# Idle TensorE slots of a lead-in filled with unread matmuls, first scores drawn forward, masks and row powers moved

### What is the reference?

```python
# x: (6144, 128) f32, adj: (6144, 6144) int32 of 0 and 1, inp: (6144, 128) f32, weight: (128, 128) f32
scores = jnp.where(adj > 0, einsum('md,de,ne->mn', x, weight, inp), NEG_PAD)
atten = softmax(scores / 0.07, axis=1)
out = layernorm(x + atten @ inp)
```

### What was edited?

`keep_busy(count)` issues matmuls of 128x512 into `O`, which no one reads; they stand ahead of the turns and, four each, before the turns of steps -12, -8, -4 and 0. The first two score steps come between key turns 1 and 2. Late key pieces come four steps later. The first mask waits for two low parts of the keys and the second for four (before: none, and four for the third). The row powers of group 1 move from step -3 to step 13, its exact rows on GpSimd from tile 8 to tile 11, its turns to steps 21 and 25.

```diff
         def x_at(t):
-            g = (t + 31) // 48
-            return g if (t + 31) % 48 == 0 and 1 <= g < GROUPS else None
+            return next((g for g in range(1, GROUPS) if t == (48 * g - 31 if g > 1 else 21)), None)
...
         def rows_at(t):
-            g = (t + 51) // 48
-            return g if (t + 51) % 48 == 0 and 1 <= g < GROUPS else None
+            return next((g for g in range(1, GROUPS) if t == (48 * g - 51 if g > 1 else 13)), None)
 
         def late_k_at(t):
-            j = (t + LEAD_IN) // 4
+            j = (t + LEAD_IN - 4) // 4
             return K_EARLY + j if (t + LEAD_IN) % 4 == 0 and 0 <= j < KB - K_EARLY else None
...
-                if r == 8 and g + 1 < GROUPS:
+                if r == (8 if g else 11) and g + 1 < GROUPS:
                     even_rows(g + 1)
...
-                if n == 1:
+                if n == 0:
+                    pool.wait_ge(v_low, 2)
+                make_mask(2 * n)
+                if n == 0:
                     pool.wait_ge(v_low, K_EARLY)
-                make_mask(2 * n)
...
+            def keep_busy(count):
+
+                for _ in range(count):
+                    nc.tensor.matmul(O[:], ident16[:], qT[0][:, 0], start=True, stop=True)
+
...
+            pe.wait_ge(ident16_ready, 1)
+            pe.wait_ge(qhigh_set, 1)
+            keep_busy(6)
             turn_magnitudes(2)
+            keep_busy(3)
             spread_powers(2)
-            pe.wait_ge(ident16_ready, 1)
-            for j in range(K_EARLY):
-                turn_k(j)
+            keep_busy(6)
+            turn_k(0)
+            turn_k(1)
             for t in range(FIRST, LAST):
+                if t == FIRST + 2:
+                    turn_k(2)
+                    turn_k(3)
+                if FIRST + 4 < t <= 0 and t % 4 == 0:
+                    keep_busy(4)
...
             copy_k(1)
-            v_high_part(K_EARLY)
             copy_k(3)
...
                 dve.wait_ge(mask_ready, pair + 1)
+                if U == 1 and i >= 1:
+                    dve.wait_ge(v_low, 4 * (i - 1) + 2 * part + 2)
...
             copy_k(2)
-            v_low_part(K_EARLY)
```

More of the change, by code:

```diff
@@ L143, in x_at @@
         def x_at(t):
-            g = (t + 31) // 48
-            return g if (t + 31) % 48 == 0 and 1 <= g < GROUPS else None
+            return next((g for g in range(1, GROUPS) if t == (48 * g - 31 if g > 1 else 21)), None)
         def q_at(t):
-            g = (t + 23) // 48
-            return g if (t + 23) % 48 == 0 and 1 <= g < GROUPS else None
+            return next((g for g in range(1, GROUPS) if t == (48 * g - 23 if g > 1 else 25)), None)
         def rows_at(t):
-            g = (t + 51) // 48
-            return g if (t + 51) % 48 == 0 and 1 <= g < GROUPS else None
+            return next((g for g in range(1, GROUPS) if t == (48 * g - 51 if g > 1 else 13)), None)
         def late_k_at(t):
-            j = (t + LEAD_IN) // 4
+            j = (t + LEAD_IN - 4) // 4
             return K_EARLY + j if (t + LEAD_IN) % 4 == 0 and 0 <= j < KB - K_EARLY else None
```

### What does the profiler show before the change?

The page is one execution under the profiler, slowest core; times in us unless marked ns, Lnnn a source line. Parts: engine busy times, 40 slices in busy tenths (PEclk is TensorE's granted clock), DMA queues, the critical chain, the costliest instruction groups (busy, mean ns, idle before and its releaser), DMA issues.

```text
span 964.7 us, 15722 instructions
## 1 busy us (share of the span) xinstructions
PE 924.5 (96%) x4926; PEld 508.1 (53%) x4926; DVE 875.0 (91%) x1641; ACT 650.5 (67%) x827; POOL 709.8 (74%) x699
## 2 busy tenths in 40 slices
PE   2789999999999999999999999999999999999995
PEld 1345555555555555555555555555555555555553
DVE  6898899899899899999999999989989989989985
ACT  2676766667666776766776766777666766667772
POOL 2998676976877877877787787687697687787620
PEclk9989999999999999999999999999999999999998
DMA  9699999999999999999999999999999999999953
GB/s 296 195 231 252 264 264 265 237 251 260 237 257 269 242 272 251 253 260 269 258 257 258 259 271 247 253 258 271 268 238 252 268 246 273 264 239 260 201 95 66
DMA packets 360131, 237.03 MB, mean 246 GB/s; under 512 B 304624, under 2 KB 323184, under 8 KB 360048
## 3 DMA queue, kind: packets, MB, share of 16 engines
q1 hardware_dynamic: 360048, 236.03, 101.3%
HBM read 157.35 MB, written 3.15 MB: 166 GB/s over the span
## 4 chain that ended last, share of the span: by engine, by line
PE 77%; DVE 13%; issue 7%; ACT 2%; DMA 0%; DVEq 0%; POOL 0%; POOLq 0%; ACTq 0%; SPq 0%
PE O L429 11%; PE O L431 11%; PE O L430 11%; PE S L411 10%; PE S L413 10%; PE S L412 10%; PE T L388 10%; DVE scores L621 5%; DVE rows L656 3%; DVE acc L671 1%; PE T L395 1%; PE T L369 1%; ACT scores L489 1%; DVE v_low L595 1%; DVE x_res L699 1%
## 5 line engine op out<-in xcount | busy, mean ns | idle before, releaser
L287 POOL TENSOR_SCALAR mask<-adj_sb 128x1024 bf16<-128x1024 int32 x288 | 327.9, 1139 | 179.5 <-DVE rows L656 152.5
L489 ACT ACTIVATE scores<-scores,nbias,e_row 128x2048 f32<-128x2048 f32 x144 | 301.6, 2094 | 149.9 <-DVE nbias L631 149.9
L289 POOL TENSOR_SCALAR mask<-mask 128x1024 bf16<-128x1024 bf16 x288 | 314.5, 1092 | 23.9
L646 DVE SCALAR_TENSOR_TENSOR pT<-T,pT 128x512 f16<-128x512 f32 x288 | 197.6, 686 | 52.5 <-ACT pT L502 47.1
L411 PE MATMUL S<-kT,qT_high 128*128 128x512 f16 x576 | 220.4, 383 | 1.9 <-DVE half_peak L621 1.8
L412 PE MATMUL S<-kT,qT_high 128*128 128x512 f16 x576 | 220.1, 382 | 0.0
L413 PE MATMUL S<-kT,qT_low 128*128 128x512 f16 x576 | 219.8, 382 | 0.0
L429 PE MATMUL O<-pT,v_high 128*128 128x512 f16 x576 | 218.3, 379 | 0.9 <-DVE pT L646 0.6
L431 PE MATMUL O<-pT,v_low 128*128 128x512 f16 x576 | 218.3, 379 | 0.0
L430 PE MATMUL O<-pT,v_high 128*128 128x512 f16 x576 | 218.3, 379 | 0.0
L502 ACT ACTIVATE pT<-T 128x512 f16<-128x512 f32 x288 | 168.3, 584 | 58.9 <-PE T L388 58.9
(11 more groups left out here) (77 smaller groups left out, 587.9 us busy)
## 6 DMA issues: line engine op xcount, KB each, us to landing
adj_sb<-in_adj_dram SPq DMA_DIRECT2D x288, 512.0 KB, 5.0
x_res<-in_x_dram SPq DMA_DIRECT2D x12, 256.0 KB, 3.4
out_dram<-o_sb SPq DMA_DIRECT2D x11, 256.0 KB, 3.3
scores<-in_L_gnn_input_dram SPq DMA_DIRECT2D x3, 768.0 KB, 7.6
pT<-rows SPq DMA_TRANSPOSE x144, 6.9
scores<-in_L_gnn_input_dram SPq DMA_DIRECT2D x1, 512.0 KB, 8.2
scores<-in_L_gnn_input_dram SPq DMA_DIRECT2D x1, 256.0 KB, 6.5
out_dram<-o_sb SPq DMA_DIRECT2D x2, 128.0 KB, 1.8
```

Of the source, the lines that this page charges most:

```text
L287: nc.gpsimd.tensor_scalar(half_mask, adj_sb[:, m % ADJ_RING], 1.0, 0.0, ALU.min, ALU.max).then_inc(clamped, 1)
L289: nc.gpsimd.tensor_scalar(half_mask, half_mask, BIG, -BIG, ALU.mult, ALU.add).then_inc(mask_ready, 1)
L489: nc.scalar.activation(p, p, ACT.Exp, bias=nbias[:, U % 2, i:i + 1], scale=e_row[:, U // THIRDS % 2, i:i + 1], accum_out=sums[:, U % 3, i: ...
```

### How long did it take before?

| what | before |
|---|---|
| median of 3 runs | 966.86 us (966.46 to 967.79) |
| profiled execution, time and span | 966.53 us, span 964.7 us |
| TensorE busy, whole span | 924.5 us (96%) |
| VectorE, GpSimd, ScalarE busy | 875.0, 709.8, 650.5 us |
| TensorE busy in 20 to 60 us, by windows | 2.69, 4.32, 4.31, 3.39, 3.39, 2.53 of 5 us each, then 6.45 of 10 |
| TensorE busy in 60 to 100 us, in 100 to 940 us | 40.00 of 40, 837.36 of 840 us |
| VectorE busy in 40 to 60 us | 4.96 and 4.93 of 5, 9.90 of 10 us |
| GpSimd busy in 25 to 50 us | 4.67 or 4.68 of each 5 us |
| transposing DMA `pT<-rows`, issue to landing | median 6.9 us |

### What happened to the run time?

The edit hardly moved the run time (+0.3%).

The changed kernel takes 970.11 us (median of 6 runs, 968.88 to 970.76) where the kernel before took 967.08 us beside it: a ratio of 1.003 with a 95% interval of 1.0017 to 1.0043. It is slower by about 3 us, outside the range that was given and on the other side. Its profiled execution took 969.97 us, with a span of 967.1 us.

What follows compares the result with a forecast made beforehand. TensorE was taken as full from about 60 us, the lead-in as bound by VectorE. A gain of at most 2.8 us, less slow matmuls and a little for row powers, left about 2 us: 964.9 us, range 962.4 to 966.9 us.

Steps and rivals of the forecast that it cites:

- VectorE about 6.4 us earlier: Lead-in: first mask addition from 30.33 to about 27 us, and 3.05 us of row powers moved out, together about 6.4 us.
- TensorE cannot use it, since the first transpose stands behind GpSimd: First product at 62.14 us: its transpose, issued at 51.42 us behind the thirteenth mask, lands at 58.3 us, leaving 3.8 us slack.
- All later masks about 1 us late: GpSimd in the lead-in: second mask near 24 us, later masks about 1 us later, transpose landing near 59.3 us, gain at most 2.8 us.
- The case named as the strongest way to the other side: Masks fall 2.5 us behind and slow matmuls take another 1.7 us, more than spending the 3.8 us gain: 967.3 us.
- A good part of 1.7 us for slow matmuls after the wait: TensorE after its 4 us wait: matmuls of 0.63 in place of 0.38 us for about 3.4 us, half of it lost.
- What moves the start of the full stretch moves the end by as much: TensorE from about 60 us has no idle time to speak of, so a shift of its start shifts the end equally.
- the 0.8 us or so that were charged: Taken off the gain of at most 2.8 us for slow matmuls and row powers at step 13, leaving about 2 us.

### Why was the prediction wrong?

The prediction said 964.9 us, 2 us faster; the change made the kernel 3 us slower (ratio 1.003, 1.0017 to 1.0043).

**The main cause.** The first product on TensorE needs a transposing DMA that SyncE issues, in program order, behind a load that waits for GpSimd's thirteenth mask. The change made VectorE 6.9 us and TensorE 8.7 us early there and that mask 3.83 us late (53.73 us in place of 49.90). So TensorE waited 7.81 us and started the product only 0.91 us earlier, and the slow clock behind the wait (1.65 us) and one key turn moved behind it (0.43 us) took more than that. With those transposes alone issued one tile earlier in SyncE's order, the wait was 2.01 us, no slow matmuls followed, and the kernel took 965.29 us, a ratio of 0.9992 (0.9983 to 1.0002) in place of 1.003. With the first masks alone no longer made to wait for VectorE, the wait was 3.66 us and the ratio 1.0001.

**VectorE about 6.4 us earlier: right.** First mask addition 26.79 us (27 was estimated), second block of rows 6.88 us earlier. The row powers (the powers of two that scale the rows of x, 3.05 us of small operations) took 1.6 us in their new place, and TensorE did not wait for them.

**TensorE cannot use it, since the first transpose stands behind GpSimd: right.** It was the binding wait, and the only one of that size. The wait was put at some 4 us and was 7.81 us, since TensorE was ready earlier and the transpose landed later than was thought.

**All later masks about 1 us late: the step that failed.** The thirteenth mask started 3.83 us late, and the transpose was issued 3.82 us late. The third mask alone started 2.16 us late (26.94 in place of 24.78 us): it now follows the second mask, and that was begun at 24.68 us, while the kernel before made its first two masks in time that is idle now. I put the second mask near 24 us and did not add its full length of 2.3 us, which by itself gives 1.5 us. On the next ten masks GpSimd lost another 1.67 us (26.79 in place of 25.12 us); I had taken its pace as fixed. So the first product started at 61.23 us and not near 59.3 us, and the gain there was 0.91 us in place of 2.8 us. The case named as the strongest way to the other side, masks 2.5 us behind, was too mild. A second size was off to the other side: I took 6.9 us from issue to landing, the median of all transposes, but from its issue to the first product it was 5.9 to 6.2 us in the changed kernel and its four variants. With 6.0 us in its place I estimate the slack before at 4.7 us, not 3.8 us, and 4.7 less 3.82 us is the gain that was measured.

That VectorE is what slowed GpSimd over those ten masks is in part shown. With the row powers put back (together with GpSimd's exact rows and a turn of x, which come later), the thirteenth clamp ended 0.96 us sooner. Why the loss is also smaller without the hold, the wait that the change puts before the first two masks (25.44 us for the ten), no run shows.

GpSimd and VectorE slow each other in these rows: two low parts (VectorE's making of the low float16 half of the keys) take 1.41 us with GpSimd idle and 2.21 us with masks beside them. The Trainium skill, page "SBUF — State Buffer", section "Who interferes with whom", says that a VectorE instruction with two SBUF inputs and a GpSimd instruction that reads SBUF contend for a port that they share, and that whichever comes second blocks. The trace agrees in kind: the low part has two such inputs, and mask halves of 1.04 us grow to 1.36 and 1.90 us. The hold gained 0.80 us on the first two low parts and lost 1.05 us on the next two, so that it did not bring the first mask addition forward, and it cost the first transpose 3.08 us.

**A good part of 1.7 us for slow matmuls after the wait: right in size, too small in the sum.** It cost 1.65 us, in full, since all of it fell behind the first product. The Trainium skill, page "TensorE: Matmul & The Clock Gate", section "HAM oscillation — how this bites in real kernels", describes waits for a DMA after which the engine starts at the lower clock. The runs agree: matmuls behind waits of 3.66, 6.61 and 7.81 us for the transpose took 0.58 and 0.63 us, and the one behind a wait of 2.01 us took 0.38 us. In the kernel before, behind a wait of 3.54 us for VectorE, the first matmuls still took 0.38 us and the slow ones began 1.3 us later.

**What the sum left out.** The key turns moved by four steps, and one more falls behind the first product: 0.43 us, read from the trace; no run moved them back alone.

**What moves the start of the full stretch moves the end by as much: did not hold.** The first product started 0.91 us earlier, and the last turn of the output came 2.38 us later; with the transposes issued one tile earlier these were 6.63 us earlier and 0.65 us earlier. TensorE's full stretch still has waits for VectorE's peaks, and slow matmuls and moved turns lengthen it.

Together these give the miss of 5.0 us, as far as one profile of each kernel shows it: 1.9 us at the first product, 1.2 us from there to step 25 (a matmul that both kernels have, at 97.74 against 96.56 us; 2.08 us in place of the 0.8 us or so that were charged), 1.2 us behind step 25, and 0.6 us outside the span.

**What stays open.** Of the 1.20 us behind step 25, 0.44 and 0.35 us come at two waits of TensorE for VectorE (0.40 us at 677.61 us and 0.32 us at 753.72 us), ahead of which small operations of VectorE took 0.45 and 0.36 us longer than before. Waits of 0.28 to 0.34 us at the same two places show in the profiles of all four variants, so none of what they undo is alone the cause; what moved the small operations is not shown, and of the kernel before there is one profile only. The other 0.4 us comes in small pieces. The remaining 0.6 us of the 3.0 lies outside the spans: the measured time exceeds the span by 1.7 to 1.9 us in the kernel before and in the variant without the unread matmuls, and by 1.8 to 3.1 us in the kernels that have them. Why is not shown. Without the unread matmuls the ratio was 1.0029, so on the whole they made no difference.

### What carries over to other kernels?

Before making a lead-in faster, find what the first instruction of the full stretch needs from each engine and queue, and by how much each is early: here the transpose had an estimated 4.7 us to spare, and a change that drew VectorE forward by 6.9 us and TensorE by 8.7 us took 3.8 us of those from it by starting GpSimd's masks late. An idle engine early on (GpSimd here, making two masks ahead) may be the slack that the full stretch lives on; delaying it is paid at the end of a chain, through a queue that issues in order. And where a wait cannot be avoided, it cost less here a few microseconds before the full stretch than right in front of it, since the slow matmuls that followed then fell into time that was waited away.

### What was not expected of the hardware?

Taking 3.05 us of VectorE's small operations out of a busy stretch ahead of the first product cost TensorE time: with them back in their old place the kernel was 1.30 us ahead at step 25 of the profiles, and the ratio was 1.0018 in place of 1.003, though the intervals of the two overlap. With them in their old place there were two waits, of 3.93 and 1.67 us, and the slow matmuls stood between the two; without them there was one wait of 7.81 us, and the slow matmuls (1.65 us) stood behind the first product.

The row powers took 3.05 us in the lead-in, beside a GpSimd that was never idle, and 1.6 us at step 13, where GpSimd stood still for 1.38 us to wait for them; one of their operations on 128x4 elements took 0.89 us in the lead-in and 0.17 us at step 13.
